# A Mamba block: the order of the scan's semaphore waits, and the place of the gate product in VectorE's order

## The edit

The scans' three waits are turned round, so that the one for the input term is the last; the gate product's wait for out_proj stands first; and the gate product moves from behind the second to behind the third input term of the first chunk.

```diff
             def scan_unit(g, par, m, k, n):
                 s = NC * g + 2 * m + k
+                need(dve, s_y, QN * s + n - NH + 1)
+                need(dve, s_dec, ND * s + n + 1)
                 need(dve, s_dbu, ND * s + n + 1)
-                need(dve, s_dec, ND * s + n + 1)
-                need(dve, s_y, QN * s + n - NH + 1)
...
                 if half == 0:
+                    need(dve, s_y, QN * s + n - NH + 1)
+                    need(dve, s_dec, ND * s + n + 1)
                     need(dve, s_dbu, ND * s + n + 1)
-                    need(dve, s_dec, ND * s + n + 1)
-                    need(dve, s_y, QN * s + n - NH + 1)
...
             def gate_y(g, par, m):
                 M = NP * g + m
+                if m == 0:
+                    need(dve, s_oc, NP * (g - 1))
                 need(dve, s_sz, M + 1)
                 need(dve, s_y, 2 * QN * (M + 1))
-                if m == 0:
-                    need(dve, s_oc, NP * (g - 1))
...
                     item(g, par, m, 0, input_terms, k, 1)
+                    item(g, par, m, 0, scan_unit, k, 1)
+                    item(g, par, m, 0, input_terms, k, 2)
                     if k == 0:
                         item(g, par, m, -1, gate_y)
-                    item(g, par, m, 0, scan_unit, k, 1)
-                    item(g, par, m, 0, input_terms, k, 2)
                     if k == 1:
                         item(g, par, m, 2, make_dt)
```

## What the kernel has to compute

```python
shift, scale, gate = split(silu(c) @ ada_w.T + ada_b)
xn = layernorm(x) * (1 + scale) + shift
x_in, z = split(xn @ in_proj_w.T)               # 1024 channels each
u = silu(causal_conv4(x_in) + conv_b)
dt_r, B, C = split(u @ x_proj_w.T)               # 64, 16, 16
dt = softplus(dt_r @ dt_proj_w.T + dt_proj_b)
h_t = h_{t-1} * exp(dt_t * A) + (dt_t * u_t) * B_t     # 16 states per channel
y_t = sum_n h_t[n] * C_t[n] + D_param * u_t
out = x + gate * ((y * silu(z)) @ out_proj_w.T)
```

## Where the time went without the edit

| | before |
|---|---|
| median of 3 runs | 3602.51 us (3602.35 to 3602.53) |
| profiled execution, its span | 3602.41 us, 3600.6 us |
| busy: VectorE, GpSimd, TensorE, ScalarE | 93%, 92%, 84%, 81% |
| VectorE idle before its 768 input terms (L932) | 30.7 us in all |
| GpSimd idle before its 1024 state products (L1051) | 142.1 us in all |
| input term of unit 2, first chunk, pair at 1793.35 us | starts 1801.08, takes 1.23 us |
| TensorE's wait for GpSimd before sum 2 of that pair | 0.29 us |
| ScalarE's first softplus operation of that pair | starts 1810.95 us |
| ScalarE's wait before the second chunk's last decays | 1.04 us |

### Its profile

The page is one execution under the profiler, slowest core; times in us unless marked ns, Lnnn a source line. Parts: engine busy times, 40 slices in busy tenths (PEclk is TensorE's granted clock), DMA queues, the critical chain, the costliest instruction groups (busy, mean ns, idle before and its releaser), DMA issues.

```text
span 3600.6 us, 63634 instructions
## 1 busy us (share of the span) xinstructions
PE 3009.0 (84%) x19452; PEld 1930.8 (54%) x19452; DVE 3350.8 (93%) x2581; ACT 2931.1 (81%) x6460; POOL 3308.2 (92%) x1669
## 2 busy tenths in 40 slices
PE   6678888888888888888888888888888888888876
PEld 3445555555555555555555555555555555555544
DVE  0599999999999999999999999999999999999996
ACT  4788888888888888888888888888888888878774
POOL 0599999999999999999999999999999999999996
PEclk8789999999999999999989999999999999999988
DMA  7565555555655555656555556556556555555431
GB/s 224 157 176 163 176 171 174 163 176 168 177 165 174 171 166 173 181 159 177 172 169 170 177 164 178 170 166 176 167 172 179 165 169 173 172 161 173 145 114 59
DMA packets 277564, 601.38 MB, mean 167 GB/s; under 512 B 27025, under 2 KB 93841, under 8 KB 277234
## 3 DMA queue, kind: packets, MB, share of 16 engines
q1 hardware_dynamic: 277234, 597.27, 55.6%
HBM read 477.89 MB, written 119.28 MB: 166 GB/s over the span
## 4 chain that ended last, share of the span: by engine, by line
POOL 41%; issue 36%; DVE 14%; ACT 4%; PE 3%; DMA 1%; POOLq 1%; SPq 0%; DVEq 0%; ACTq 0%
POOL h L1051 27%; POOL dbu L1060 7%; DVE h L942 5%; POOL dbu_third L1069 4%; POOL dtx L1076 4%; DVE ps_dbu L932 3%; DVE h L975 3%; DVE h L963 2%; ACT dec L773 1%; DVE h L960 1%; POOLq L245 1%; DMA xs_rows<-xs 1%; PE ps_zo L554 1%; ACT L855 0%; DMA xsh<-xs_rows 0%
## 5 line engine op out<-in xcount | busy, mean ns | idle before, releaser
L1051 POOL TENSOR_TENSOR h<-h,c_bc 128x1024 f32<-128x1024 f32 x1024 | 2405.3, 2359 | 142.1 <-DVE h L942 118.2
L773 ACT ACTIVATE dec<-rep,a_neg 128x256 f32<-128x256 f32 x2816 | 1193.7, 495 | 218.6 <-DVE h L942 217.8
L942 DVE TENSOR_TENSOR_SCAN h<-dec,ps_dbu 128x1024 f32<-128x1024 f32 x512 | 1169.4, 2284 | 42.9 <-ACT dec L773 1.4
L542 PE MATMUL ps_sum<-h,fold 128*32 128x256 f32 x8192 | 690.3, 410 | 501.3 <-POOL h L1051 496.0
L932 DVE TENSOR_TENSOR ps_dbu<-rep,ps_b 128x1024 f32<-128x1024 f32 (+1 forms) x768 | 875.3, 1140 | 30.7 <-DVE h L975 0.5
L802 ACT ACTIVATE ps_dbu<-rep,a_neg 128x256 f32<-128x256 f32 x1024 | 447.0, 468 | 272.4 <-DVE h L963 240.7
L542 PEld LDWEIGHTS ps_sum<-h,fold 128*32 128x32 f32 x8192 | 164.9, 110 | 891.0 <-POOL h L1051 772.8
L525 PE MATMUL ps_zo<-xz,w_in 128*128 128x256 f32 x2048 | 640.4, 467 | 1.3 <-issue 1.3
L1060 POOL TENSOR_TENSOR dbu<-rep,b_bc 128x1024 f32<-128x1024 f32 x256 | 604.4, 2361 | 0.0
L975 DVE TENSOR_TENSOR_SCAN h<-ps_dbu,dbu 128x512 f32<-128x512 f32 x512 | 593.3, 1200 | 6.8 <-ACT ps_dbu L802 6.7
L525 PEld LDWEIGHTS ps_zo<-xz,w_in 128*128 128x128 f32 x2048 | 455.9, 234 | 186.6 <-issue 115.6
(11 more groups left out here) (92 smaller groups left out, 2629.4 us busy)
## 6 DMA issues: line engine op xcount, KB each, us to landing
rep<-dtx_rows SPq DMA_DIRECT2D x512, 512.0 KB, 4.5
dtx_rows<-dtx SPq DMA_DIRECT2D x512, 128.0 KB
xs_rows<-xs SPq DMA_DIRECT2D x128, 262.0 KB, 2.3
xsh<-xs_rows SPq DMA_DIRECT2D x128, 262.0 KB, 3.4
xsh<-xs_rows SPq DMA_DIRECT2D x128, 261.5 KB, 4.3
xsh<-xs_rows SPq DMA_DIRECT2D x128, 261.0 KB, 5.1
xsh<-xs_rows SPq DMA_DIRECT2D x128, 260.5 KB, 5.8
x_ln<-x SPq DMA_DIRECT2D x32, 512.0 KB, 6.2
```

The costliest lines, as they stand in the source:

```text
L542: last = nc.tensor.matmul(ps_y[j * CB:(j + 1) * CB, a * T:(a + 1) * T], fold[:, :], h[:, i % NH, j, :], start=False, stop=(n == QN - 1))
L773: last = nc.scalar.activation(dec[:, n, j, :], rep[:, k, 0, j, :], ACT.Exp, scale=a_neg[:, 2 * m + k, j, n:n + 1])
L942: v.tensor_tensor_scan(h[:, n, :, :].rearrange("p c t -> p (c t)"), dec[:, n, :, :].rearrange("p c t -> p (c t)"), ps_dbu[:, :], 0.0, ALU. ...
L1051: nc.gpsimd.tensor_tensor(hb, hb, c_bc[:, par, n, :][:, None, :].to_broadcast([P, NB, T]), ALU.mult).then_inc(s_hc, 1)
```

## Expected

VectorE was taken to bound the kernel at 26.8 us a pair. Shorter gaps alone would give 3562 us, but stalls from TensorE's later start add about 0.5 us a pair, 64 us over 128: 3666 us, range 3558 to 3745.

## On the chip

The kernel now needs 9.1% more time.

The changed kernel took 3932.2 us (median of 5, 3928.29 to 3938.79), the kernel before 3602.53 us beside it. The ratio is 1.0914, 95% interval 1.0901 to 1.0926: slower by some 330 us, or 330 / 128 = 2.58 us per pair of chunks.

The account below looks back on a forecast made before the run.

Parts of the forecast that it names:

- The later start: TensorE's skip product: about 3.5 us later, GpSimd waits absorb 0.97, 0.40 and 0.29, dt_proj 1.85 later; 64 us in all.
- ScalarE's slack: ScalarE behind dt_proj: third decays end 1.46 us before their scan; for og and last decays only 1.04 us of waiting.
- the sum: Third decays come some 1.6 us later against 1.46 us to spare: VectorE's scan stalls 0.14 us.
- The clock: TensorE behind the skip wait: a longer single pause could lower its clock for later matmuls and cost more; no size given.
- The wait order: VectorE's gap before a scan directly behind its input term: 0.12 to 0.04 us, four a pair, some 40 us, 3562 us.
- the other effect: TensorE's later start stalls VectorE some 0.55 us, so its shorter gaps no longer set the pair; 64 us more in all.
- VectorE's own order: Gate product on VectorE: takes the same 0.68 us and hides one gap at either place.

## Looking back

### Why the prediction had the side right and the size wrong

The prediction was 3666 us, with at most 3745; the kernel took 3932.2 us. It foresaw the slower side through the later start of TensorE's work, which does cost time, but most of the loss came from the clock, to which it gave no price.

**Main cause.** The gate product stands one scan and one input term later, so TensorE's skip product starts 9.19 us into a pair, where it started 5.56 us in, in the pair that the prediction read. TensorE has nothing to do meanwhile (a wait of 3.35 us in a pair in the middle, 390 us in 127 waits over the run), its granted clock falls from 1.00 to 0.52, and the next 5.9 us run at 1.2 GHz: skip 1.22 us for 0.70, sum 1.08 for 0.64, second half of in_proj_z 3.70 for 1.99. These stand ahead of dt_proj and softplus, for which VectorE then waits, 287 us more than before. With 2.0 us of repeated matmuls in the pause, and the skip product at least as late, the kernel took 3677.12 us. So at least 3932 - 3677 = 255 of the 330 us go to the clock. The 3677 - 3603 = 74 us left are the later start and the cost of the repeated matmuls themselves, which overran the gate product in half of the pairs.

**The later start, right in mechanism and near in size.** The step said: 3.5 us later, of which waits for GpSimd take up 1.66 us, leaves dt_proj 1.85 us later, and beyond ScalarE's slack costs 0.5 us a pair, 64 us. Measured with the pause filled, at full clock: skip 3.6 us later, dt_proj at 18.07 us into its pair for 16.30, 1.8 us later. VectorE's wait for the third decays was 0.16 us in that pair, for 0.14 in the sum. The pair took 27.12 us: 0.30 us more than the 26.82 before, and 0.39 more than the 26.73 with the new wait order alone, so 38 to 50 us in all. The pair read was one of the quarter in which TensorE stands ready for the gate product. In the others between 560 and 3100 us the skip product started as late as 7.9 us into the pair, mostly because the first half of in_proj_z ran slowly, and dt_proj hardly moved (16.35 us on average): its waits for GpSimd took that up.

**The clock, the step that failed.** The prediction summed the chain at the durations of full clock, put the fall of the clock in one sentence, and gave it no price. The runs showed at least 255 us in its place. With the slow stretch, dt_proj starts 20.74 us into the pair, 4.4 us later: 3.63 - 1.66 + 2.47, the last being what the stretch from skip to dt_proj lost (it takes 11.55 us, and took 10.74 - 1.66 = 9.08 before without the waits). The price could have been read from the trace of before. In the pair behind the one read, TensorE waited 1.83 and 1.68 us and then ran slowly:

```profile
1820.39 0.64 PE L542 MATMUL ps_sum<-h,fold 128*32 128x256 f32 x8 [1.83 <-POOL h L1051]
1822.71 1.08 PE L542 MATMUL ps_sum<-h,fold 128*32 128x256 f32 x8 [1.68 <-POOL h L1051]
1823.72 3.78 PE L525 MATMUL ps_zo<-xz,w_in 128*128 128x256 f32 x8
```

Its granted clock from 1822.70 us on (stretch, its length, busy time and matmuls, granted clock, DMA share, GB/s):

```profile
1822.70:1828.10 5.40, 5.39 (x18) 0.52 0.37 136
```

The first half of in_proj_z took 3.78 us in place of 1.99. This was no exception: between 560 and 3100 us that half took over 2.2 us in 66 of 94 pairs. VectorE waited for nothing in those pairs, as the slow work stood ahead of the skip product, where the chain had slack. The change did not bring the half clock into the kernel; it moved it behind the skip product, where VectorE ends up waiting for it. So the trace had a half-clock stretch of 5.4 us behind shorter pauses than the one the change makes. Two short groups that take some 0.5 us more each and one that takes 1.7 us more are 2.7 us a pair.

The Trainium skill, in "TensorE: Matmul & The Clock Gate", section "What's actually happening", has two states of the clock, 1.2 and 2.4 GHz, set by how busy TensorE has been of late. By that rule, the trace agrees: 0.52 and 1.00. Its section "HAM oscillation — how this bites in real kernels" tells of a kernel that waits in each tile and falls back each time. The trace agrees here too: 127 of 128 pairs wait in front of the skip product, and nine skip products in a row between 1000 and 1260 us all took 0.96 to 1.22 us, for 0.59 to 0.70 with the pause filled.

**The wait order, sized wrong.** The prediction took the gap of 0.12 us between an input term and its scan for the cost of two waits already met, and expected 0.08 us of it back, four times a pair, some 40 us unless the other effect hid it. With the new order alone an input term and its scan stood 1.33 us apart for 1.35. That is 0.02 us each time, 0.08 us a pair (26.73 for 26.81 in the middle), or some 10 us over 128 pairs. The kernel's time did not show even that: 3605.89 us, 1.0005 of before (0.9995 to 1.0015). The comparison with the input term's shorter gap of 0.04 us was no evidence, as the two instructions differ in more than their waits. What else the gap holds wasn't tried.

**VectorE's own order, of no account, as predicted.** The gate product costs 0.68 us at either place. With the second half of in_proj_z moved ahead of the skip product, and the late gate product kept, the kernel took 3605.07 us. With the gate product early but the skip product held until the third input term, it took 3866.04 us.

### What to carry to other kernels

An engine off the critical path has slack only for work that comes on time: before an operation that releases TensorE is moved later, look at what stands behind the release in TensorE's order, and lay the longer pause beside the granted clock. If the trace shows a stretch at half clock behind pauses of like size or shorter, count the work behind the new pause at half clock. Where TensorE has independent matmuls in its order behind the release, moving them ahead of it fills the pause and shortens the chain at once: here that took 3932 us to 3605. That is the time of the kernel before, 3603 us, and no gain over it. A half-clock stretch that costs nothing today can cost all of its length once a change moves it behind the release. Putting the waits already met first was worth 0.02 us a time, too little to show in the kernel's time.

### What the runs showed that was not expected

- More work made the kernel faster: 2.0 us of useless matmuls a pair took 3932 us down to 3677.
- The half-clock stretch outlasted its cause: 5.9 us in the changed kernel and 5.8 us with the skip product held (1821.3 to 1827.1 us, 0.52), with TensorE busy all along.
- The length of the last pause alone doesn't tell whether the clock falls: behind 2.06 us it stayed at 1.00, behind 2.20 us it was 0.52, and behind 1.57 us in another run the second group on already took 3.27 us for 1.99. Filling more (3.0 us, 3750 us) was worse than filling less (2.0 us, 3677 us).
- The half clock was in the kernel before as well, in 66 of 94 pairs in the middle, and cost nothing there. With the pause filled by 2.0 us it was still there in 46 of 93 pairs, ahead of the skip product.
